# Ranking the product keys one tile ahead, and taking masks and the output bias off TensorE, in an eight-stage Flamingo block

## The chip, the cores and the metric

The kernel runs on one core of a Trainium2 chip. Its time is the device time of one execution in microseconds (us), the median of several executions. The engines of a core run side by side, each in its own order: PE (TensorE: matrix products, its weight loads are PEld), DVE (VectorE), ACT (ScalarE), POOL (GpSimd), and SP (SyncE), which issues most DMA transfers. They wait for one another only through semaphores (`wait_ge`, `then_inc`). PE writes to PSUM, which has eight banks of 2 KB per partition; everything else lies in SBUF.

## The reference

A residual stream `x` of 2 x 1024 tokens with 256 features goes through four layers, each a gated cross-attention to 77 context tokens and a gated feed-forward part. Two kinds of stage matter here.

Layers 1 and 2 attend with 16 heads of 16 features; masked context keys get a large negative number, and the output has a bias:

```python
logits = jnp.einsum('bhqd,bhkd->bhqk', q, k) / jnp.sqrt(jnp.float32(DH))
logits = logits + mask * -1000000000.0           # layer 2: where(mask == 0, -inf)
attn = jax.nn.softmax(logits, axis=-1)
out = jnp.einsum('bhqk,bhkd->bhqd', attn, v)
return out @ Wo + bo                             # x += tanh(gate) * this
```

The feed-forward part of layer 2 looks experts up by product keys. Per token and head (8 heads) it takes the 16 best of 64 similarities on each of two sides, the 16 best sums of a first and a second, and the experts that belong to them:

```python
s1, i1 = jax.lax.top_k(sim[0], K)
s2, i2 = jax.lax.top_k(sim[1], K)
final_scores, pk = jax.lax.top_k(all_scores, K)  # all s1 + s2
hidden = jax.nn.gelu(jnp.einsum('btd,bthkd->bthk', x_norm, wd), approximate=False)
out = jnp.einsum('bthk,bthkd->btd', hidden * jax.nn.relu(final_scores), wu)
```

## The kernel before

The stages run one after another; each processes the 2048 tokens as 16 tiles of 128. No scheduler decides anything: the order on each engine is the order in which its function (`@block.tensor` for PE, `@block.vector` for DVE, `@block.scalar` for ACT) writes its instructions, and semaphore counts tie the engines together.

**Head attention** (`heads_attention`, tiles named `xh_`, run for layer 1 and for layer 2, 32 tiles in all). A tile has 16 x 77 = 1232 scores per token in three banks (462, 462 and 308 columns). For each bank PE first multiplies a row of ones by the mask (`mask_w`, two rows at partitions 0 and 32 that add up to the fp32 mask, L862) and then accumulates the scores on it (L864). DVE takes row maxima (L1061) and subtracts them while it copies the scores to `probs` (L1068); ACT takes the exponential (L989); PE turns the probabilities in ten pieces through the single bank `PT` (L879), ACT copies them out (L997, L1000, L1001); PE multiplies them with the values, chunk by chunk, into windows of two or three heads (L890), after a matmul with zeros has opened the whole bank (L886). DVE normalises, PE turns (L901) and projects (L909) and adds the gated output bias by another matmul with ones (L910); DVE adds the bank to `x` (L1093). The loop is staggered: while tile n is turned and attended, the scores of n+1 are made, and tile n-1 is projected.

**Product keys** (`product_key_experts`, tiles `pk_`, 16 tiles). Instead of gathering experts, the kernel computes all 4096 of them per token and weights them. Per tile: PE turns the row of x (`turn_x`, L1862) and computes similarities (L1875, two fills of a bank); DVE ranks them (`ranks`, then `bounds` for the 16th best sum), builds for every head the scores `value` that reach the bound, zero elsewhere (`values`, L2071 and L2076), and `hot`, a one-hot of the first key's number (`hot_rows`, L2086, eight chunks of 16 tokens in a ring of three); PE turns `number` (L1889) and `value` (L1897, 16 fills) and computes all hidden units (L1883, 8 fills), ACT copies them out (L1993) or takes Gelu (L1979); PE contracts `valueT` with `hot` to the weights (`weights`, L1910, eight chunks in the banks `W`), DVE multiplies `hidden` by them (`weigh`, L2093), PE projects (L1920) and DVE adds the result to x (`leave`, L2099). A *fill* is one pass of 512 columns through a `WORK` bank; the two WORK banks are used in turn, in the order of `tile_fills`.

## Time and profile before

| | |
|---|---|
| median of 3 runs | 3257.48 us (3256.03 to 3263.08) |
| the profiled execution's own time | 3264.96 us |
| its span, first to last instruction | 3263.1 us |
| PE busy | 2726.2 us (84%) |
| DVE busy | 2025.4 us (62%) |
| ACT busy | 1098.1 us (34%) |
| POOL busy | 304.0 us (9%) |
| mean granted TensorE clock | 0.917 |

Busy time is not work at full rate: matmuls are pipelined, and their ends are modelled, so the step from one start to the next tells more than a duration. In the rows below, "x64" at the end of a row of the timeline is a number of like instructions one behind another, the second column is the time from the first's start to the last's end, and the brackets give the idle time before the row and what ended it. An fp32 matmul shows as two instructions, a transpose and an fp32r matmul as one.

### The profile page before, as it was taken

Reading aid. Unit: us, or ns where it says so; the run is one execution under the profiler, and the core shown is the slowest. Engines: PE = TensorE matmul, PEld = TensorE weight load, DVE = VectorE, ACT = ScalarE, POOL = GpSimd, SP = SyncE. Lnnn points to the kernel's source line nnn. Section 1 sums busy time; section 2 is a strip of 40 time slices with the busy share of each in tenths; the row PEclk is TensorE's granted clock in tenths of the full one; section 3 lists DMA queues with packets and bytes.
Section 4 is the critical chain, followed back from the end, with each engine's and each line's share of the span. In section 5 each row is a group of like instructions: output and inputs, shape, how many; then the busy total and the mean of one; then the engine's idle time right before and its main releaser. Section 6 shows DMA issues by size and latency. Waiting matters only on the chain. (4 is left out here: it accounts for less than half of the span.)

```text
span 3263.1 us, 58002 instructions
## 1 busy us (share of the span) xinstructions
PE 2726.2 (84%) x24002; PEld 2294.6 (70%) x24002; DVE 2025.4 (62%) x5524; ACT 1098.1 (34%) x2088; POOL 304.0 (9%) x274
## 2 busy tenths in 40 slices
PE   5998987999499699998999999986884498876994
PEld 4786766999477588888888888875773244446994
DVE  4335446777544667788678877765666466636774
ACT  3222323666243121122211222112322054543663
POOL 0000002443100000000000000000000000002552
PEclk8998987999699799999999999997998588987998
DMA  2000003655200300000000000001001200003664
GB/s 63 1 1 17 1 25 138 212 213 205 78 1 1 136 2 2 2 2 2 2 2 2 2 1 2 2 15 41 1 1 54 92 21 36 22 7 123 207 213 155
DMA packets 59396, 171.14 MB, mean 52 GB/s; under 512 B 14459, under 2 KB 40062, under 8 KB 52734
## 3 DMA queue, kind: packets, MB, share of 16 engines
q0 software_dynamic: 15456, 110.90, 9.8%
q1 hardware_dynamic: 43678, 56.54, 5.2%
q8 instruction: 190, 3.11, 0.4%
q14 instruction: 72, 0.59, 0.1%
HBM read 140.94 MB, written 26.21 MB: 51 GB/s over the span
## 5 line engine op out<-in xcount | busy, mean ns | idle before, releaser
L1652 PE MATMUL ps<-ex_xT,ex_parts 128*115 128x256 f32 (+1 forms) x2760 | 356.7, 286 | 18.9 <-DVE ex_parts L1740 15.5
L1652 PEld LDWEIGHTS ps<-ex_xT,ex_parts 128*115 128x115 f32 (+1 forms) x2760 | 339.2, 186 | 23.5 <-issue 19.3
L1910 PE MATMUL ps<-pk_valueT,pk_hot 128*64 128x32 f32 x8192 | 306.7, 262 | 11.0 <-ACT pk_valueT L1993 11.0
L1910 PEld LDWEIGHTS ps<-pk_valueT,pk_hot 128*64 128x64 f32 x8192 | 304.2, 154 | 14.0 <-ACT pk_valueT L1993 14.0
L1979 ACT ACTIVATE pk_hidden<-ps 128x512 f32<-128x512 f32 x128 | 76.4, 597 | 689.6 <-PE ps L1883 689.6
L1883 PE MATMUL ps<-pk_xT,pk_down 128*128 128x128 f32 x2048 | 249.0, 279 | 6.6 <-ACT pk_valueT L1993 6.6
L1883 PEld LDWEIGHTS ps<-pk_xT,pk_down 128*128 128x128 f32 x2048 | 238.5, 194 | 13.9 <-ACT pk_valueT L1993 12.6
L2583 DVE TENSOR_REDUCE ah_partial<-ps 128x8 f32<-128x1024 f32 (+2 forms) x192 | 178.2, 954 | 112.9 <-PE ps L2457 111.0
L2093 DVE TENSOR_TENSOR pk_hidden<-pk_hidden,ps 128x512 f32<-128x512 f32 x128 | 88.1, 688 | 249.8 <-PE ps L1910 249.8
L1920 PE MATMUL ps<-pk_up,pk_hidden 128*128 128x256 f32 x1024 | 225.3, 381 | 12.6 <-DVE pk_hidden L2093 12.6
L1920 PEld LDWEIGHTS ps<-pk_up,pk_hidden 128*128 128x128 f32 x1024 | 193.7, 190 | 40.2 <-DVE pk_hidden L2093 14.1
L1897 PE MATMUL ps<-g_ident,pk_value 128*128 128x128 f32 x1024 | 162.2, 292 | 60.9 <-DVE pk_value L2076 38.9
L1740 DVE TENSOR_TENSOR ex_parts<-mx_raw,ex_parts 128x690 fp32r<-128x690 f32 (+4 forms) x253 | 203.7, 851 | 4.7 <-ACT ex_parts L1695 3.8
L1897 PEld LDWEIGHTS ps<-g_ident,pk_value 128*128 128x128 f32 x1024 | 131.9, 194 | 90.9 <-DVE pk_value L2076 49.9
L1695 ACT ACTIVATE ex_parts<-mx_raw 128x690 fp32r<-128x690 f32 (+4 forms) x253 | 177.1, 761 | 54.5 <-PEq L137 54.5
L2543 ACT ACTIVATE ah_probs<-ps 128x1024 f32<-128x1024 f32 (+1 forms) x160 | 145.5, 938 | 146.7 <-PE ps L2476 146.3
L1668 PE MATMUL ps<-ex_parts,ex_h_parts 115*128 115x256 f32 (+1 forms) x1380 | 183.3, 282 | 2.7 <-DVE ex_h_parts L1763 2.7
L2076 DVE SCALAR_TENSOR_TENSOR pk_value<-pk_value,pk_least 128x512 f32<-128x512 f32 x256 | 175.4, 748 | 2.3
L1668 PEld LDWEIGHTS ps<-ex_parts,ex_h_parts 115*128 115x128 f32 (+1 forms) x1380 | 172.5, 190 | 3.1 <-DVE ex_h_parts L1763 3.1
L1993 ACT ACTIVATE pk_valueT<-ps 128x512 f32<-128x512 f32 x256 | 146.1, 595 | 73.0 <-PE ps L1897 72.8
L2071 DVE TENSOR_TENSOR pk_value<-pk_best,pk_sims 128x512 f32<-128x512 f32 x256 | 159.4, 685 | 0.0
L2086 DVE TENSOR_TENSOR pk_hot<-pk_numberT,pk_iota 128x1024 f32<-128x1024 f32 x128 | 153.5, 1220 | 0.0
(388 smaller groups left out, 4499.8 us busy)
## 6 DMA issues: line engine op xcount, KB each, us to landing
ex_results<-result SPq DMA_DIRECT2D x32, 256.0 KB, 2.8
q_parts<-ph_qkT SPq DMA_DIRECT2D x12, 512.0 KB, 4.1
ah_q<-q_parts SPq DMA_DIRECT2D x32, 192.0 KB
normal<-rt_rows SPq DMA_DIRECT2D x2, 2048.0 KB, 7.5
pk_down<-in_L_ffn_down SPq DMA_DIRECT2D x1, 4096.0 KB, 18.3
pk_up<-in_L_ffn_up SPq DMA_DIRECT2D x1, 4096.0 KB
ah_k<-k_parts SPq DMA_DIRECT2D x16, 192.0 KB
g_x<-in_x SPq DMA_DIRECT2D x1, 2048.0 KB
```

The costliest lines, as they stand in the source:

```text
L1652: last = nc.tensor.matmul(ps[0:R, bank, j * SLOTS:(j + 1) * SLOTS], parts[:, b % 2, left, w:w + R], xT[:, b % 2, right, k, :], start=(k + ...
L1668: last = nc.tensor.matmul(ps[:, Y + n, 0:D], h_parts[0:R, u % 2, left, j * SLOTS + n * P:j * SLOTS + (n + 1) * P], parts[0:R, b % 2, right ...
L1695: nc.scalar.activation(parts[:, b % 2, 0, start:start + size], raw[:, b % 2, start:start + size], ACT.Copy)\
L1740: nc.vector.tensor_tensor(parts[:, b % 2, 1, start:start + size], raw[:, b % 2, start:start + size], parts[:, b % 2, 0, start:start + size ...
L1883: last = nc.tensor.matmul(ps[:, bank, n * P:(n + 1) * P], down[:, c, 4 * k + n, :], xT[:, t % 2, c, :], start=(c == 0), stop=(c == DC - 1))
L1897: last = nc.tensor.transpose(ps[:, bank, n * P:(n + 1) * P], value[:, half, :, :, 4 * own + n].rearrange("p h a -> p (h a)"), g.ident[:])
L1910: last = nc.tensor.matmul(ps[half * KEYS:(half + 1) * KEYS, W + n % WBUF, i * HALF:(i + 1) * HALF], hot[:, n % RING, i, :], valueT[:, half ...
L1920: last = nc.tensor.matmul(ps[:, Y, 0:D], hidden[:, j, :], up[:, j, :], start=(j == 0), stop=(j == HALF - 1))
L2071: last = nc.vector.tensor_tensor(value[:, half, h], ranked[:, h, 0, :].unsqueeze(2).broadcast_to([P, TOP, HALF]), keys[:, h].unsqueeze(1). ...
L2076: nc.vector.scalar_tensor_tensor(out=part, in0=part, scalar=least[:, h:h + 1], in1=part, op0=ALU.is_ge, op1=ALU.mult).then_inc(value_ready, 1)
L2086: nc.vector.tensor_tensor(hot[:, n % RING], tokens.unsqueeze(2).broadcast_to([P, CHUNK, KEYS]), iota[:].unsqueeze(1).broadcast_to([P, CHUN ...
L2583: return nc.vector.tensor_reduce(partial[:, n % 2, sort, :, p, t], src, AX_X, ALU.max)
```

## The change

Head attention: the mask is no longer multiplied in by PE. `add_mask` on DVE reads a bank of scores, adds the mask (broadcast over heads) and writes `probs` in SBUF; maxima and subtraction then work on `probs`, and a score bank is free for PE after `add_mask` (`masked`) instead of after the subtraction. The matmul with zeros goes: the first chunk of values has a full-width copy, zero outside its two heads (`values_first`, 272 columns), and opens the bank. The matmul with the bias goes: GpSimd adds the gated bias (`bo_gated`) to all 16 tiles of `x` at the start of the stage, and `add_up` waits for that (`x_biased`). The set-up of the matmul operands on DVE goes too.

Product keys: similarities are made two tiles ahead and behind the weights of a tile, ahead of its projection; the ranks of the next tile are spread over DVE's weighing of this one, its bounds follow right behind; the hidden fills alternate with the value fills; three WORK banks instead of two, three W banks instead of four.

```diff
@@ heads_attention @@
-                nc.tensor.matmul(out, ones[:], mask_w[:, n // TB, 0:width, :].rearrange("p h k -> p (h k)"), start=True, stop=False)
...
-                nc.tensor.matmul(ps[:, MIX, 0:NH * V], ones[:], zero_w[:], start=True, stop=False)
-                for c in range(HKC):
+                nc.tensor.matmul(ps[:, MIX, 0:NH * V], probsT[:, n % 2, 0, :], values_first[:, n // TB].rearrange("p h v -> p (h v)"),
+                                 start=True, stop=False)
+                for c in range(1, HKC):
...
-                nc.tensor.matmul(ps[:, OUT, D:2 * D], ones[:], bo_w[:, n // TB, :], start=False, stop=True).then_inc(y_ready, 1)
...
+            pool.wait_ge(xn_ready, TILES)
+            for n in range(TILES):
+                x = tile_of(g.x, n)
+                nc.gpsimd.tensor_tensor(x, x, bo_gated[:, n // TB, :], ALU.add).then_inc(x_biased, 1)
...
+            def add_mask(n, j):
                 dve.wait_ge(scored, 3 * n + j + 1)
                 heads, bank = score_bank(n, j)
+                width = heads.stop - heads.start
+                nc.vector.tensor_tensor(probs[:, n % 2, heads, :], bank.rearrange("p (h k) -> p h k", k=NKEY),
+                                        mask[:, n // TB, :].unsqueeze(1).broadcast_to([P, width, NKEY]), ALU.add).then_inc(masked, 1)
...
             def centre(n):
+                if n >= 2:
+                    dve.wait_ge(pT_psum_ready, 3 * (n - 1))
+                add_mask(n, 0)
+                add_mask(n, 1)
                 row_maxima(n, 0)
                 row_maxima(n, 1)
-                if n >= 2:
-                    dve.wait_ge(pT_psum_ready, 3 * (n - 1))
+                add_mask(n, 2)
                 subtract(n, 0)
                 row_maxima(n, 2)
                 subtract(n, 1)
@@ product_key_experts @@
-        W, WORK, XT, Y = 0, 4, 6, 7
-        WBUF = 4
+        W, WORK, XT, Y = 0, 3, 6, 7
+        WBUF, WORKBUF = 3, 3
...
-            fills = [("hidden", t, k) for k in range(HID_FILLS // 2)]
-            if t < TILES - 1:
-                fills += [("sims", t + 1, j) for j in range(SIM_FILLS)]
-            for k in range(VT_FILLS):
-                fills.append(("value", t, k))
-                if k % 4 == 1:
-                    fills.append(("hidden", t, HID_FILLS // 2 + k // 4))
+            if t == 0:
+                fills = [("hidden", t, k) for k in range(HID_FILLS)] + [("value", t, k) for k in range(VT_FILLS)]
+            else:
+                fills = [("hidden", t, 0)]
+                for k in range(VT_FILLS):
+                    fills.append(("value", t, k))
+                    if k % 2 == 1 and 1 + k // 2 < HID_FILLS - 1:
+                        fills.append(("hidden", t, 1 + k // 2))
+                fills.append(("hidden", t, HID_FILLS - 1))
+            if t + 2 < TILES:
+                fills += [("sims", t + 2, j) for j in range(SIM_FILLS)]
...
                 weights(t)
+                if t + 2 < TILES:
+                    turn_x(t + 2)
+                    similarities(t + 2)
...
+                if t:
+                    leave(t - 1)
+                if more:
+                    first_ranks(t + 1)
                 for k in range(CHUNKS):
                     weigh(CHUNKS * t + k)
                     if k + RING < CHUNKS:
                         hot_rows(CHUNKS * t + k + RING)
+                    if more and k == 1:
+                        second_ranks(t + 1)
+                    if more and k == 2:
+                        first_places(t + 1)
+                    if more and k == 4:
+                        second_places(t + 1)
+                if more:
+                    bounds(t + 1)
```

PE in the loop of the head attention, before, from the third score bank of a tile to its first chunk of values (`mask_w`, `bo_w` and `zero_w` are the three operands named above):

```order
L862 MATMUL ps<-xh_mask_w,xh_ones 128x308
L864 MATMUL ps<-xh_keys,xh_qT 128x308
L879 MATMUL ps<-g_ident,xh_probs 128x128
L879 MATMUL ps<-g_ident,xh_probs 80x128
L909 MATMUL ps<-xh_wo_gated,xh_mixedT 128x256 x2
L910 MATMUL ps<-xh_bo_w,xh_ones 128x256
L850 MATMUL ps<-xh_xT,xh_wq 128x128 x4
L886 MATMUL ps<-xh_zero_w,xh_ones 128x272
L890 MATMUL ps<-xh_values_w,xh_probsT 128x34
```

The same stretch after the change:

```order
L860 MATMUL ps<-xh_keys,xh_qT 128x308
L874 MATMUL ps<-g_ident,xh_probs 128x128
L874 MATMUL ps<-g_ident,xh_probs 80x128
L905 MATMUL ps<-xh_wo_gated,xh_mixedT 128x256 x2
L848 MATMUL ps<-xh_xT,xh_wq 128x128 x4
L881 MATMUL ps<-xh_values_first,xh_probsT 128x272
L886 MATMUL ps<-xh_values_w,xh_probsT 128x51
L886 MATMUL ps<-xh_values_w,xh_probsT 128x34
```

Five instructions per tile go (two more masks stand ahead of the other two banks), and the first chunk becomes 272 columns wide.

PE in the product keys, before, from the projection of one tile into the fills of the next (`pk_down` are the hidden fills, `pk_value` the value fills, `pk_sim_w` the similarities):

```order
L1920 MATMUL ps<-pk_up,pk_hidden 128x256 x32
L1883 MATMUL ps<-pk_xT,pk_down 128x128 x32
L1862 MATMUL ps<-g_ident,pk_row 128x128 x2
L1875 MATMUL ps<-pk_sim_w,pk_xT 128x512 x4
L1889 MATMUL ps<-g_ident,pk_number 128x128
L1897 MATMUL ps<-g_ident,pk_value 128x128 x8
L1883 MATMUL ps<-pk_xT,pk_down 128x128 x8
L1897 MATMUL ps<-g_ident,pk_value 128x128 x16
L1883 MATMUL ps<-pk_xT,pk_down 128x128 x8
L1897 MATMUL ps<-g_ident,pk_value 128x128 x16
```

After the change, from the weights of one tile:

```order
L1919 MATMUL ps<-pk_valueT,pk_hot 64x32 x256
L1871 MATMUL ps<-g_ident,pk_row 128x128 x2
L1884 MATMUL ps<-pk_sim_w,pk_xT 128x512 x4
L1929 MATMUL ps<-pk_up,pk_hidden 128x256 x32
L1892 MATMUL ps<-pk_xT,pk_down 128x128 x8
L1898 MATMUL ps<-g_ident,pk_number 128x128
L1906 MATMUL ps<-g_ident,pk_value 128x128 x8
L1892 MATMUL ps<-pk_xT,pk_down 128x128 x8
L1906 MATMUL ps<-g_ident,pk_value 128x128 x8
L1892 MATMUL ps<-pk_xT,pk_down 128x128 x8
```

Row turn and similarities moved from between the hidden and the value fills to between weights and projection, and hidden fills now stand one by one between pairs of value fills.

DVE in the product keys, before, from the last three weighings of a tile on:

```order
L2093 TENSOR_TENSOR pk_hidden<-pk_hidden,ps 128x32x16 x3
L2019 TENSOR_SCALAR pk_row<-g_x,pk_agg,pk_scale 128x256
L2026 MAX pk_best<-pk_sims 128x8 x16
L2029 MATCH_REPLACE pk_rest<-pk_best,pk_sims 128x64 x16
L2032 MAX pk_best<-pk_rest 128x8 x16
L2034 MAX_INDEX pk_index<-pk_best,pk_sims 128x8 x8
L2037 MAX_INDEX pk_index<-pk_best,pk_rest 128x8 x8
L2041 CAST pk_number<-pk_index 128x128
L2048 TENSOR_TENSOR pk_pairs<-pk_best 128x8x16
```

After the change, from the first three chunks of `hot` on:

```order
L2107 TENSOR_TENSOR pk_hot<-pk_numberT,pk_iota 128x1024 x3
L2038 MAX pk_best<-pk_sims 128x8 x16
L2041 MATCH_REPLACE pk_rest<-pk_best,pk_sims 128x64 x16
L2116 TENSOR_TENSOR pk_hidden<-pk_hidden,ps 128x32x16
L2107 TENSOR_TENSOR pk_hot<-pk_numberT,pk_iota 128x1024
L2116 TENSOR_TENSOR pk_hidden<-pk_hidden,ps 128x32x16
L2107 TENSOR_TENSOR pk_hot<-pk_numberT,pk_iota 128x1024
L2047 MAX pk_best<-pk_rest 128x8 x16
L2116 TENSOR_TENSOR pk_hidden<-pk_hidden,ps 128x32x16
L2107 TENSOR_TENSOR pk_hot<-pk_numberT,pk_iota 128x1024
L2053 MAX_INDEX pk_index<-pk_best,pk_sims 128x8 x8
L2116 TENSOR_TENSOR pk_hidden<-pk_hidden,ps 128x32x16
```

The ranks, which all stood behind the weighing, now stand ahead of it (first ranks) and within it; the second places and the number follow behind the fifth weighing, and the bounds behind the eighth.

## Rows read from the trace of the kernel before

**Rows 1.** Windows: us; busy of PE, PEld, DVE, ACT, POOL; granted clock; DMA.

```profile
303.00:412.00 109.00, 108.04 (x619) 80.86 (x620) 46.06 (x96) 44.67 (x100) 0.00 (x0) 1.00 0.00 1
404.00:430.00 26.00, 26.00 (x130) 18.85 (x130) 9.92 (x21) 8.77 (x20) 0.00 (x0) 0.87 0.00 1
1188.38:2129.68 941.30, 861.86 (x10907) 775.73 (x10906) 717.73 (x2622) 214.87 (x406) 0.00 (x0) 1.00 0.01 2
```

**Rows 2.** Timeline of one tile of head attention, all engines: start, length, work.

```profile
331.91 0.48 PE L862 MATMUL ps<-xh_mask_w,xh_ones 33*128 33x462 f32 x1
...
335.99 0.41 PE L862 MATMUL ps<-xh_mask_w,xh_ones 33*128 33x308 f32 x1
336.10 0.60 ACT L997 ACTIVATE xh_probsT<-ps 128x512 f32<-128x512 f32 x1 [1.17 <-PE ps L879]
336.22 0.63 DVE L1068 TENSOR_TENSOR xh_probs<-ps,xh_row_max 128x462 f32<-128x462 f32 x1
...
336.95 0.38 PE L879 MATMUL ps<-g_ident,xh_probs 128*128 128x128 f32 x2
...
339.53 0.39 PE L886 MATMUL ps<-xh_zero_w,xh_ones 33*128 33x272 f32 x1
...
339.84 2.42 PE L890 MATMUL ps<-xh_values_w,xh_probsT 128*128 128x34 f32 x20
340.15 1.23 ACT L989 ACTIVATE xh_probs<-xh_probs 128x1232 f32<-128x1232 f32 x1
...
342.19 0.48 PE L862 MATMUL ps<-xh_mask_w,xh_ones 33*128 33x462 f32 x1
...
342.60 1.04 PE L864 MATMUL ps<-xh_keys,xh_qT 128*128 128x462 f32 x2
```

**Rows 3.** Groups on POOL at the start of layer 1's attention.

```profile
L122 POOL TENSOR_TENSOR xh_rstd<-xh_power,g_minus_half 128x16 f32<-128x16 f32 x1 | 2.9, 2893 | 5.8 <-DVE xh_power L110 5.8
L968 POOL MEMSET xh_values<- 128x512 f32 x1 | 0.5, 524 | 187.5 <-POOLq L137 187.5
```

**Rows 4.** Timeline of PE, product keys, first and second tile.

```profile
1154.61 19.01 PE L1910 MATMUL ps<-pk_valueT,pk_hot 128*64 128x32 f32 x512 [0.69 <-ACT pk_valueT L1993]
1174.49 14.05 PE L1920 MATMUL ps<-pk_up,pk_hidden 128*128 128x256 f32 x64 [0.87 <-DVE pk_hidden L2093]
1188.38 7.31 PE L1883 MATMUL ps<-pk_xT,pk_down 128*128 128x128 f32 x64
...
1196.89 3.70 PE L1875 MATMUL ps<-pk_sim_w,pk_xT 128*128 128x512 f32 x8 [0.98 <-ACT pk_xT L1962]
...
1201.12 1.17 PE L1897 MATMUL ps<-g_ident,pk_value 128*128 128x128 f32 x8 [0.42 <-DVE pk_value L2076]
...
1206.65 0.71 PE L1897 MATMUL ps<-g_ident,pk_value 128*128 128x128 f32 x4 [0.20 <-ACT pk_valueT L1993]
1207.20 2.00 PE L1883 MATMUL ps<-pk_xT,pk_down 128*128 128x128 f32 x16
...
1221.65 19.20 PE L1910 MATMUL ps<-pk_valueT,pk_hot 128*64 128x32 f32 x512 [0.69 <-ACT pk_valueT L1993]
```

**Rows 5.** Timeline of DVE, product keys, first and second tile.

```profile
1142.95 3.49 DVE L2086 TENSOR_TENSOR pk_hot<-pk_numberT,pk_iota 128x1024 f32<-128x1024 f32 x3
...
1174.58 2.12 DVE L2026 MAX8 pk_best<-pk_sims 128x8 f32<-128x64 f32 x16
...
1179.96 2.13 DVE L2032 MAX8 pk_best<-pk_rest 128x8 f32<-128x64 f32 x16
...
1185.38 0.98 DVE L2048 TENSOR_TENSOR pk_pairs<-pk_best 128x128 f32<-128x128 f32 x7
...
1190.62 2.49 DVE L2071 TENSOR_TENSOR pk_value<-pk_best,pk_sims 128x512 f32<-128x512 f32 x4
...
1211.35 3.49 DVE L2086 TENSOR_TENSOR pk_hot<-pk_numberT,pk_iota 128x1024 f32<-128x1024 f32 x3
...
1226.65 0.69 DVE L2093 TENSOR_TENSOR pk_hidden<-pk_hidden,ps 128x512 f32<-128x512 f32 x1 [0.56 <-PE ps L1910]
```

More of the change, by code:

```diff
@@ L1865, in free_bank @@
             def free_bank(fill):
-                if fill >= 2:
-                    pe.wait_ge(emptied, fill - 1)
-                return WORK + fill % 2
+                if fill >= WORKBUF:
+                    pe.wait_ge(emptied, fill - WORKBUF + 1)
+                return WORK + fill % WORKBUF
             def similarities(t):
@@ L1931, in _ @@
             similarities(0)
+            turn_x(1)
+            similarities(1)
             pe.wait_ge(down_loaded, 16)
@@ L1971, in similarities @@
                     nc.scalar.activation(sims[:, t % 2, j * 8:(j + 1) * 8, :].rearrange("p s k -> p (s k)"),
-                                         ps[:, WORK + fill % 2, :], ACT.Copy).then_inc(emptied, 1)
+                                         ps[:, WORK + fill % WORKBUF, :], ACT.Copy).then_inc(emptied, 1)
             def hidden_units(t, k):
@@ L1978, in hidden_units @@
                 act.wait_ge(filled, fill + 1)
-                nc.scalar.activation(hidden[:, 4 * k:4 * k + 4, :].rearrange("p j n -> p (j n)"), ps[:, WORK + fill % 2, :],
+                nc.scalar.activation(hidden[:, 4 * k:4 * k + 4, :].rearrange("p j n -> p (j n)"), ps[:, WORK + fill % WORKBUF, :],
                                      ACT.Gelu).then_inc(emptied, 1)
@@ L1992, in turned_values @@
                     act.wait_ge(weight_ready, CHUNKS * t)
-                nc.scalar.activation(valueT[:, 4 * k:4 * k + 4, :].rearrange("p j n -> p (j n)"), ps[:, WORK + fill % 2, :], ACT.Copy)\
+                nc.scalar.activation(valueT[:, 4 * k:4 * k + 4, :].rearrange("p j n -> p (j n)"), ps[:, WORK + fill % WORKBUF, :], ACT.Copy)\
                     .then_inc(emptied, 1)
             act.wait_ge(gain_loaded, 16)
-            turned_x(0)
-            similarities(0)
+            for n in range(2):
+                turned_x(n)
+                similarities(n)
             for t in range(TILES):
@@ L2007, in _ @@
                     elif k == 0:
-                        turned_x(t + 1)
-                        similarities(t + 1)
+                        turned_x(t + 2)
+                        similarities(t + 2)
         @block.vector
@@ L2120, in _ @@
             dve.wait_ge(iota_loaded, 16)
-            for t in range(TILES):
-                if t < TILES - 1:
-                    take_row(t + 1)
-                ranks(t)
-                bounds(t)
-                if t:
-                    leave(t - 1)
+            take_row(1)
+            first_ranks(0)
+            second_ranks(0)
+            first_places(0)
+            second_places(0)
+            bounds(0)
+            for t in range(TILES):
+                more = t < TILES - 1
+                if t + 2 < TILES:
+                    take_row(t + 2)
                 for half in range(2):
```

84 lines of the change are left out of this document (40 added, 44 removed).

## The prediction

> **What bounds the kernel now.** I read first the windows of the two loops that the change touches, then one tile of each on the timeline, then DVE beside it. In the head attention PE is busy 108.04 of 109.00 us, DVE 46.06 and ACT 44.67 [rows 1]: the stage is TensorE's, and whatever PE doesn't have to do there comes off the time, as long as nobody else gets late. In the product keys 14 tiles take 941.30 us, 67.24 each; PE is busy 861.86 us, DVE 717.73, so 51.3 us per tile [rows 1]. There the reader is to see two things: PE is the fuller engine, yet it stands still about twelve times a tile in short waits, named in brackets in [rows 4], on two engines that are themselves not full. Durations overlap: the projection lasts 14.05 us and the next row starts 13.89 us after it [rows 4], so each row ends in about 0.16 us that isn't PE's time. I therefore count from start to start, and a bracket costs its number plus 0.16.
>
> **Head attention: what goes.** A mask matmul of 462 columns costs 0.41 us (342.19 to 342.60), that of 308 columns 0.07 less by the durations 0.41 and 0.48 [rows 2], so 0.34: 1.16 us for three. The zero matmul costs 0.31 (339.53 to 339.84) [rows 2]; the bias matmul is of the same kind with 256 instead of 272 columns, and I give it 0.31 too. The first chunk grows from 34 to 272 columns. Its price: the 20 instructions of ten chunks take 2.35 us (339.84 to 342.19), 0.12 each; a 462-column instruction takes (1.04 - 0.16) / 2 = 0.44 [rows 2], so 272 columns 0.26 and the pair of instructions 0.28 more than now. Net 1.16 + 0.62 - 0.28 = 1.50 us per tile.
>
> **Head attention: what becomes late.** Two things. First the bank PT: ACT empties the second piece of turned probabilities at 336.10 + 0.60 = 336.70, and PE wants the bank at 336.95 [rows 2]. The mask matmul of 0.34 that stood between goes, so PE arrives at 336.61 and waits 0.1 to 0.15: 1.37 left. Second DVE. After the change it makes nine passes per tile instead of six. The nearest row is the 462-column pass from PSUM, 0.63 us, 0.56 from start to start [rows 2]. From the second bank of scores on it has eight passes, five of 462 and three of 308 columns, about 4.0 us as an estimate from that row. In a tile of 8.9 us the second bank is ready near 2.9 us, so DVE is done at 7.0, ACT's exponential of 1.23 us [rows 2] at 8.3, and PE wants it at 8.9 + 1.1 = 10.0. Slack 1.7 us: the added masks hide behind PE. DVE would need 5.7 us for what I price at 4.0 before PE waits. Its whole work, some 6.3 us, fits 8.9.
>
> Fifteen of 16 tiles of a layer gain 1.37. At the start of the loop I take back 1.1 per layer: the first exponential comes 0.7 later, since two more passes stand in front of it, and one mask matmul lies in a wait that stays. The last tile gives 0.6. So 15 x 1.37 - 1.1 + 0.6 = 20 per layer, **40 us** for both. The DVE set-up that goes I cost at nothing: PE is waiting for ACT's copies of the values then.
>
> **The bias on GpSimd.** Two small products and 16 additions of 256 columns per layer, and `add_up` waits for them. No row shows such an addition. Below: a fill of 512 columns takes 0.52 us, so 0.26. Above: the power of 16 columns takes 2.9 us [rows 3], 0.18 per column, so 46 us each. I take less than 1 us, as an addition is nearer to the fill than to a power; 18 of them are then done within 18 us of the set-up, and the first `add_up` comes some 25 us behind it. Cost nothing; cover 25 us for three operations. The Trainium skill (GPSIMD Engine Reference, § 8 Key points) speaks against the move: GpSimd shares its SBUF interfaces with VectorE, with contention for VectorE instructions that have two SBUF inputs, as the new `subtract` has; no run here shows it yet. As a mechanism of this kernel it is a rival below.
>
> **Product keys: what goes.** Second tile, from its first hidden fill at 1188.38 [rows 4]. Four hidden fills, turning the row and the wait for `xT` take 8.51 us to 1196.89; that stays, in another place. Similarities and number end with a wait for DVE's values, 0.42 + 0.16 = 0.58. The value phase, 1201.12 to 1221.65, is 20.53 us for 16 value and 4 hidden fills. A value fill alone is 0.50 to 0.55 us (1206.65 to 1207.20; two of them 1.17 - 0.16), a hidden one 2.00 - 0.16 = 1.84, so the work is 8.5 + 7.4 = 15.9 and the waiting 4.6. Weights to projection waits 0.78 to 0.87 + 0.16: 0.94.
>
> With three WORK banks PE needs the bank that was filled three fills ago. ACT takes about 0.2 + 0.6 us after a fill; the shortest cover is two value fills, 1.0 us, and elsewhere a hidden fill of 1.84 stands between. All these waits go, the last too, since a hidden fill now stands between the last value and the weights. The wait for the second half of the values goes if DVE is ahead, the wait before the projection because similarities (4.9 us with their own wait for `xT`) stand in it. 4.6 + 0.58 + 0.94 = 6.1; a hidden fill between value fills costs 0.05 more than in a row of four ((7.31 - 0.16) / 4 = 1.79), which takes 0.15: **6.0 us per tile**, a period of 61.2.
>
> **Is DVE ahead?** Count from the end of the weights of a tile. DVE weighs (0.9), does bounds (1190.62 - 1185.38 less 0.4 for `leave`: 4.8 [rows 5]), the row (0.4) and values (1211.35 - 1190.62 = 20.7 [rows 5]): first half ready at 16.5, second at 26.8. PE does similarities 4.9, projection 13.9, a hidden fill: first value at 20.8, ninth at 32.3. Then 3 chunks of `hot`, 3.5, `leave` and first ranks 5.4 (1174.58 to 1179.96 [rows 5]): 36.1, and the weights start at 42. Slack 4 to 6 us everywhere. Queued behind `leave` is now all of this, but the projection it waits for ended at 18.8.
>
> Within the weights a chunk is 2.36 us, and DVE idles 0.56 of it [rows 5]. Inserted are second ranks, places and number, 1179.96 to 1185.38 = 5.4 us. Laid out chunk by chunk, the critical one is the seventh chunk of `hot`: third weighing and sixth `hot` to 10.7, places to 12.3, fourth weighing to 12.9, `hot` to 14.1, and PE wants it at 14.15. Stall 0.1 at most; the seven idle stretches and the lead of `hot` swallow the rest. If the insertions cost 1 us more, PE stalls 1 us.
>
> **Sum.** In the first tile DVE's values end at 1142.95 [rows 5] as before, PE ends 4 us of weights earlier (now 1154.61 [rows 4]) but has the third tile's similarities behind them: no gain at 1188.38. Fourteen periods give 14 x 6.0 = 84. One set of similarities less behind 1188.38, less the wait that it covered: 4. The last tile: now no similarities cover its ranks, and PE would reach the values at 1195.7 against 1201.1, so 5 us of waiting go there beside the 5 of its fills: 10. **98 us**. Together 138: the profiled execution goes from 3264.96 (span 3263.1) to 3127; the median is 7.5 lower, so **3119**.
>
> **Rivals.**
> - *VectorE late* (0.17). For: the seventh `hot` has no slack. Against: 10 us of idle per tile. If the ranks within the weights, or their semaphore steps, cost 1 to 2 us more, each tile loses that: 3119 + 15 to 30 = 3134 to 3149. GpSimd's additions holding VectorE off would do the same in the attention: 18 x 0.26 to 1 us twice is 9 to 36 us at worst; the rule of § 8 would put it there, 3128 to 3155, and its part of this chance is 0.04.
> - *More than counted* (0.10). One tile of attention in the window 404 to 430 ran at a granted clock of 0.87 [rows 1]; a tile of 10.28 us (331.91 to 342.19 [rows 2]) becomes about 13.4 when the lower level, 1.2 GHz, covers half of it, three times in both layers. A denser PE may lose these 10 us, and value fills at 0.50 give 8: 3100.
> - *GpSimd holds the tiles back* (0.03), the other side. If an addition costs what the power does, 46 us, `add_up` sets the pace: 18 x 46 = 830 us per layer instead of 142, 3119 + 1370 = 4490. It outweighs the gain from (142 + 25 + 69) / 18 = 13 us per addition on.
> - *TensorE's clock* (0.01). Both loops run at full clock, 2.4 GHz [rows 1]. At the lower level the 32 tiles would take up to 8 us more each, + 256: 3375. The loops have fewer waits than before, which speaks against it.
> - *No effect* (0.01): 3257, if the waits only changed their names because DVE were the real limit; 51.3 of 67.24 us says no.
>
> **Numbers.** Forecast 0.68, own range 3102 to 3134. With late VectorE and the larger gain, 3095 to 3148 leaves about 2 in 10 outside. A change under 0.2% can't be told from none here. Faster 0.95 (forecast, late VectorE, larger gain), same 0.01, slower 0.04.
>
> **What would show it.** Attention tile about 8.9 us from start to start, a short wait of PE at the turned probabilities, all 18 GpSimd operations over before the first `add_up`; product-key tile 61.2 us, no brackets within the fills, the only wait left that for `xT`, about 1 us. The prediction is wrong if PE waits for `hot` or for the exponential in every tile, if value fills still wait for ACT, or if a GpSimd addition takes over 2 us.

## The result: 5.5% faster, and more than was forecast

| | before | after |
|---|---|---|
| median beside one another | 3260.28 us (4 runs) | 3087.02 us (4 runs, 3064.11 to 3094.72) |
| ratio, 95% interval | | 0.9452 [0.9392, 0.9511] |
| the same again, later | 3265.81 us (11 runs) | 3071.41 us (6 runs), ratio 0.9404 [0.9380, 0.9428] |
| profiled execution: time, span, granted clock | 3264.96 us, 3263.1 us, 0.917 | 3064.11 us, 3062.3 us, 0.922 |

The forecast was 3119 us, its range 3095 to 3148: the gain was too small by 32 us against the first median, and by 48 us against the second. To find where, I cut both spans at the first matmul of each stage:

| segment of the span (us) | before | after | gain | forecast |
|---|---|---|---|---|
| head attention, layer 1 | 206.9 | 179.0 | 27.9 | 20 |
| head attention, layer 2 | 207.7 | 175.6 | 32.1 | 20 |
| product keys | 1120.8 | 1003.4 | 117.4 | 98 |
| causal attention (`ah_`), not touched | 334.5 | 315.3 | 19.2 | 0 |
| everything else | 1393.2 | 1389.0 | 4.2 | 0 |

So the two changed stages gave 177 us where 138 were forecast, with the same signs and in about the same proportion. The 19 us of the causal attention are not the change's. The windows of that stage (us, busy time of PE, PEld, DVE, ACT, POOL, granted clock, DMA) in the trace of before:

```profile
2568.70:2903.20 334.50, 283.36 (x2509) 144.92 (x2509) 192.50 (x248) 152.97 (x186) 0.00 (x0) 0.84 0.08 27
```

and in that of after, with the windows that answer to [rows 1] above it:

```profile
303.00:412.00 109.00, 104.17 (x692) 87.48 (x692) 73.37 (x157) 55.88 (x119) 0.00 (x0) 0.97 0.00 1
1126.60:1960.80 834.20, 824.11 (x10897) 769.98 (x10896) 708.34 (x2612) 202.93 (x402) 0.00 (x0) 1.00 0.01 2
2387.30:2702.60 315.30, 259.36 (x2483) 135.90 (x2506) 192.50 (x248) 152.55 (x185) 0.00 (x0) 0.91 0.08 29
```

The same work took 334.5 us at a clock of 0.84 and 315.3 us at 0.91. Over the fourteen profiles of this study, in none of which that stage was edited, it lasted from 314.6 us (0.91) to 341.6 us (0.81). The 27 us between them are of the size of the spread between runs of one kernel (after: 3064 to 3095 us in four runs); that is why the experiments below are read by segments, not by total times, where the effect is under 20 us.

The product keys are now full: PE busy 824.11 of 834.20 us over 14 tiles (861.86 of 941.30 in [rows 1]), 59.6 us per tile for 67.24. Thirteen of the 14 periods are 59.6 to 60.0 us, 59.8 in the mean; the last takes 56.1, as no similarities are left to compute. Some rows of one tile of head attention on PE before (start, length, work, idle time before it in brackets):

```profile
333.86 0.38 PE L901 MATMUL ps<-g_ident,xh_mixed 128*128 128x128 f32 x2
334.17 0.48 PE L862 MATMUL ps<-xh_mask_w,xh_ones 33*128 33x462 f32 x1
334.57 1.05 PE L864 MATMUL ps<-xh_keys,xh_qT 128*128 128x154 f32 x4
335.46 0.60 PE L879 MATMUL ps<-g_ident,xh_probs 128*128 128x128 f32 x4
...
337.17 1.03 PE L909 MATMUL ps<-xh_wo_gated,xh_mixedT 128*128 128x256 f32 x4
```

and a tile after, for [rows 2]:

```profile
338.11 1.02 PE L860 MATMUL ps<-xh_keys,xh_qT 128*128 128x462 f32 x2
...
339.62 0.38 PE L897 MATMUL ps<-g_ident,xh_mixed 128*128 128x128 f32 x2
339.84 0.95 PE L860 MATMUL ps<-xh_keys,xh_qT 128*128 128x154 f32 x4
340.62 0.60 PE L874 MATMUL ps<-g_ident,xh_probs 128*128 128x128 f32 x4
...
341.91 0.44 PE L874 MATMUL ps<-g_ident,xh_probs 128*128 128x128 f32 x2 [0.17 <-ACT xh_probsT L1003]
342.19 1.03 PE L905 MATMUL ps<-xh_wo_gated,xh_mixedT 128*128 128x256 f32 x4
343.05 1.05 PE L848 MATMUL ps<-xh_xT,xh_wq 128*128 128x128 f32 x8
343.94 0.62 PE L881 MATMUL ps<-xh_values_first,xh_probsT 128*128 128x272 f32 x2
...
346.33 1.02 PE L860 MATMUL ps<-xh_keys,xh_qT 128*128 128x462 f32 x2
```

A tile is 8.22 us from start to start (338.11 to 346.33), not the forecast 8.9, for 10.28 before. The wait for the bank of turned probabilities is there, 0.17 us. What the forecast does not hold is that instructions that stayed got cheaper: the queries take 0.89 us (343.05 to 343.94), before 1.09 (338.44 to 339.53); the projection 0.86, before 0.96 (337.17 to 338.13); the second bank's scores 0.78, before 0.89 (334.57 to 335.46); the turned rows ahead of them 0.22, before 0.31 (333.86 to 334.17).

The gain of the two attention segments can be added up from the starts of the tiles. Each layer has 13 steady intervals behind its first. 26 intervals at 2.06 us less are 53.6 us; in the kernel before three of them lasted 13.42 us, and none does after, which is 9.4; the first interval became longer, 14.05 to 16.47 us and 14.04 to 15.60, which takes back 4.0; what lies before the first tile and behind the last start gives 1.2. Together 60.

In the second tile of the product keys, PE's timeline has no brackets within the fills (for [rows 4]):

```profile
1168.90 3.70 PE L1884 MATMUL ps<-pk_sim_w,pk_xT 128*128 128x512 f32 x8 [0.72 <-ACT pk_xT L1973]
...
1186.25 1.95 PE L1892 MATMUL ps<-pk_xT,pk_down 128*128 128x128 f32 x16
...
1190.84 1.05 PE L1906 MATMUL ps<-g_ident,pk_value 128*128 128x128 f32 x8
1191.73 2.02 PE L1892 MATMUL ps<-pk_xT,pk_down 128*128 128x128 f32 x16
```

Two value fills take 0.89 us (1190.84 to 1191.73), 0.445 each; the forecast had priced them at 0.53, 16 to a tile.

### The profile page after: what moved, and what is told of

It is laid out like the page before. It is cut to its first block and busy times, and to the rows that moved or that the text cites. A ratio compares the mean times of both kernels' runs of the same rounds, so it can differ in the third digit from the quotient of the medians.

```text
span 3062.3 us, 57839 instructions
## 1 busy us (share of the span) xinstructions
PE 2585.5 (84%) x23817; PEld 2245.4 (73%) x23842; DVE 2054.4 (67%) x5600; ACT 1090.5 (36%) x2088; POOL 327.6 (11%) x310
## 5 line engine op out<-in xcount | busy, mean ns | idle before, releaser
L2621 DVE TENSOR_REDUCE ah_partial<-ps 128x8 f32<-128x1024 f32 (+2 forms) x192 | 178.3, 954 | 95.5 <-PE ps L2495 93.0
L1906 PE MATMUL ps<-g_ident,pk_value 128*128 128x128 f32 x1024 | 138.7, 284 | 11.8 <-DVE pk_value L2097 11.8
L2004 ACT ACTIVATE pk_valueT<-ps 128x512 f32<-128x512 f32 x256 | 137.7, 602 | 15.5 <-PE ps L1906 15.2
```

The costliest lines, as they stand in the source:

```text
L1906: last = nc.tensor.transpose(ps[:, bank, n * P:(n + 1) * P], value[:, half, :, :, 4 * own + n].rearrange("p h a -> p (h a)"), g.ident[:])
L2621: return nc.vector.tensor_reduce(partial[:, n % 2, sort, :, p, t], src, AX_X, ALU.max)
```

## The experiments

The kernels named a1 to a6 start from the kernel before, b1 to c3 from the one after. "Tile" is one tile of head attention from start to start, "period" one of product keys. a3 to a6, b1 to b3 and c1 are single runs; their totals (3241.98, 3292.32, 3219.10, 3241.36, 3134.66, 3082.76, 3073.36 and 3071.11 us) show no effect under 20 us, so tiles, periods and segments are compared.

### Each part by itself

**a1** is before with the head attention of after, **a2** before with its product keys.

> The kernel before with the head attention's part of the change alone (masks by VectorE, output bias by GpSimd, no zero matmul); the product keys are as before. By the forecast's sum this part is worth 40 us: 3260 - 40 = 3220. Theory 1 (the fp32r matmuls made their neighbours dearer, 1.77 us removed plus some 0.6 us of cheaper neighbours per tile, less a 0.2 us wait): 62 us in the two loops and nothing elsewhere, so about 3198; the tile is 8.2 us from start to start. Theory 2 (the two parts help each other, or the gain sat in TensorE's clock in the unchanged stages): the loops give 40 to 62, and the causal attention stage moves by another 0 to 20 us: 3180 to 3220, and then the stage from 2487 us on must be shorter than before at a higher granted clock.

Measured: 3196.41 us (4 runs), ratio 0.9802 [0.9751, 0.9854]. The two segments are 177.8 and 177.4 us, a gain of 59.4; the tile is the same 8.22 us. Theory 1 holds (3198).

> The kernel before with the product keys' part of the change alone (ranks one tile ahead, similarities behind the hot products, three WORK banks); the head attention is as before. By the forecast's sum 98 us: 3260 - 98 = 3162. By the comparison of the traces 116 us: 3144, a period of 59.6 us per tile. If the two parts simply add, this gain and that of the attention alone make 173 to 178 us, and what the kernel after has beyond that is the clock of the causal attention stage, whose segment (416 us before) then varies between runs of one kernel by 10 us or more.

Measured: 3145.62 us (4 runs), ratio 0.9639 [0.9588, 0.9691], segment 1000.9 us, 119.9 less; the period is 59.7 us. That is the 3144 us read from the traces, not the forecast's 3162. The gains in the segments of the two parts add up to 179.3 us where the whole change has 177.4: to within 2 us the parts neither help nor hinder each other. (The ratios multiply to 0.9448 for 0.9452, but their intervals are 0.5% wide on either side.)

### Why the neighbours got cheaper

**a3** leaves the bias matmul out, and with it the bias; the projection's last matmul now ends the group:

```
-  nc.tensor.matmul(ps[:, OUT, D:2 * D], ones[:], bo_w[:, n // TB, :], start=False, stop=True)
```

> The kernel before without the matmul that adds the output bias in the head attention (33 rows, fp32r); the bias is not added at all, everything else is as before. Forecast's pricing: the matmul costs its own 0.31 us from start to start, so a tile goes from 10.28 to 9.97 us and the two loops lose 32 x 0.31 = 10 us. Theory 1 (an fp32r matmul makes its neighbours dearer): the last projection matmul row falls from 0.96 to 0.87 us and the next tile's queries from 1.09 to 0.89, so a tile takes 9.68 us and the loops lose 19 us. The rows of the scores, with their mask matmul still there, stay at 0.88 to 0.89.

PE in one tile:

```profile
336.06 1.03 PE L909 MATMUL ps<-xh_wo_gated,xh_mixedT 128*128 128x256 f32 x4
336.93 1.05 PE L850 MATMUL ps<-xh_xT,xh_wq 128*128 128x128 f32 x8
337.91 0.39 PE L886 MATMUL ps<-xh_zero_w,xh_ones 33*128 33x272 f32 x1
```

The projection is down to 0.87, the queries to 0.98: they still have the zero product behind them, and it costs them the other 0.09. The tile takes 9.76 us (330.82 to 340.58), so one matmul of 0.31 us was worth 0.52. The segments (206.6 and 203.4 us) show only 4.6 us. The 26 steady intervals give 26 x 0.52 = 13.5. Seven of them fell under the lower clock and lasted 11.4 us each, which costs 11.4 in all, where the three of before cost 9.4: 2.0 us lost. Another 4.3 and 1.3 us went behind the start of each layer's last tile (in the first layer the window from 440 to 460 us has a granted clock of 0.82, before 1.00), and 1.0 before the first ones. That leaves 4.9. The tile at full clock is the measure here.

**a4** keeps the 33 rows and changes the number format:

```
-  nc.tensor.matmul(ps[:, OUT, D:2 * D], ones[:], bo_w[:, n // TB, :], ...)
+  nc.tensor.matmul(ps[:, OUT, D:2 * D], one[:], bo_plain[:, n // TB, :], ...)      # fp32, not fp32r
```

> The kernel before with the bias matmul in plain fp32 instead of fp32r, on the same 33 rows; nothing is left out. If it is the change of number format that makes the neighbours dearer: queries 0.89 and project 0.87 us as in the kernel after, while the bias matmul itself takes 0.4 to 0.6 us, a tile about 10.2 us. If it is the 33 rows (a matmul whose weights fill a quarter of the array): queries stay at 1.09 and project at 0.96, and a tile takes 10.4 to 10.6 us.

```profile
335.46 1.03 PE L910 MATMUL ps<-xh_wo_gated,xh_mixedT 128*128 128x256 f32 x4
336.42 0.70 PE L911 MATMUL ps<-xh_bo_plain,xh_one 33*128 33x256 f32 x2
337.04 1.16 PE L851 MATMUL ps<-xh_xT,xh_wq 128*128 128x128 f32 x8
338.13 0.39 PE L887 MATMUL ps<-xh_zero_w,xh_ones 33*128 33x272 f32 x1
```

Projection 0.96, queries 1.09, as before; the tile takes 10.60 us (330.20 to 340.80), since the matmul itself now costs 0.62 (segments 222.1 and 222.6 us). It is not the format; that it is the rows, a5 has to show.

**a5** gives all five small matmuls 128 rows:

```
-  zero, one = st.sb("zero", [P, 1]), st.sb("one", [33, P])
-  ones, mask_w = st.sb("ones", [33, P], F32R), st.sb("mask_w", [33, B, HPB, NKEY], F32R)
-  bo_w, zero_w = st.sb("bo_w", [33, B, D], F32R), st.sb("zero_w", [33, NH * V], F32R)
+  zero, one = st.sb("zero", [P, 1]), st.sb("one", [P, P])
+  ones, mask_w = st.sb("ones", [P, P], F32R), st.sb("mask_w", [P, B, HPB, NKEY], F32R)
+  bo_w, zero_w = st.sb("bo_w", [P, B, D], F32R), st.sb("zero_w", [P, NH * V], F32R)
```

> The kernel before with its five fp32r matmuls per attention tile (three masks, bias, zero) laid out on 128 rows instead of 33, the added rows being zeros; no matmul is taken away and none moves. If an instruction on 33 rows makes the instructions ahead of it and behind it dearer: queries fall from 1.09 to 0.89, project from 0.96 to 0.87, scores from 0.88 to 0.78, and a tile from 10.28 to about 9.5 us, with all five matmuls still there. If it is the number format: nothing changes, 10.28 us. If the cost of a matmul grows with its rows, the five rows of 0.31 to 0.41 us get longer, and a tile takes over 10.28 us.

Measured: 3219.10 us in one run (before beside it 3262.58), and segments of 179.5 and 178.3 us: 56.8 us of the 60.0 that the whole attention part of the change gives. (The total shows less, 43.5 us: the causal attention of this run took 341.6 us.) A tile takes 8.64 us, 0.9 less than the 9.5 expected: the mask costs 0.29 for 0.40 us and the queries 0.81, less than the 0.89 that they take with no bias matmul before them. 26 intervals at 1.64 us less are 43 us, and the three slow tiles of before, which are missing here too, 9. PE and its weight loads in a5 (start, length, work):

```profile
339.48 0.19 PEld L910 LDWEIGHTS ps<-xh_bo_w,xh_ones 128*128 128x128 f32 x1
339.50 0.47 PE L910 MATMUL ps<-xh_bo_w,xh_ones 128*128 128x256 f32 x1
339.69 0.98 PEld L850 LDWEIGHTS ps<-xh_xT,xh_wq 128*128 128x128 f32 x8
339.81 1.06 PE L850 MATMUL ps<-xh_xT,xh_wq 128*128 128x128 f32 x8
```

and the same place in the kernel before:

```profile
338.12 0.18 PEld L910 LDWEIGHTS ps<-xh_bo_w,xh_ones 33*128 33x128 f32 x1 [0.33 <-issue]
338.13 0.38 PE L910 MATMUL ps<-xh_bo_w,xh_ones 33*128 33x256 f32 x1
338.44 0.97 PEld L850 LDWEIGHTS ps<-xh_xT,xh_wq 128*128 128x128 f32 x8
338.44 1.16 PE L850 MATMUL ps<-xh_xT,xh_wq 128*128 128x128 f32 x8
```

The reader is to compare the load of the queries' first weights with its matmul. In a5 it starts at 339.69, 0.12 us ahead, while the bias matmul still runs. Behind the 33 rows it starts at 338.44 together with its matmul: nothing ran ahead, and the 0.1 us lies open. The load of the 33 rows themselves doesn't run ahead either: PEld stands idle for 0.33 us in front of it. The Trainium skill (TensorE: Matmul & The Clock Gate, LDWEIGHTS) says that a load's time goes by its columns and not by its rows; the rows agree (0.18 and 0.19 us). The same page of the Trainium skill (Step-by-step: what each phase is for) lets a load be pulled ahead of running matmuls when it goes to other row groups or to a background buffer. In these rows the load of the queries' weights is pulled ahead of a matmul on 128 rows (0.12 us) and not of one on 33.

**a6** finds the row count at which it happens, with five counts in one kernel:

```
+  rows = (64, 65, 96)[j]                       # masks of the three banks
+  nc.tensor.matmul(out, ones[0:rows], mask_w[0:rows, ...
+  ... ones[0:80], bo_w[0:80, ...               # bias
+  ... ones[0:33], zero_w[0:33], ...            # zero product
```

> The kernel before with the five fp32r matmuls of an attention tile on different numbers of rows in one kernel: the masks of the three banks on 64, 65 and 96, the bias on 80, the zero product on 33 (the rows added are zeros; nothing is left out). Known on both sides, in us from start to start, for 33 and 128 rows: the scores behind a mask 0.88 and 0.78, the turned rows ahead of one 0.31 and 0.14, or 0.53 and 0.36, the mask 0.40 and 0.29, 0.34 and 0.22; project ahead of the bias 0.96 and 0.68, queries behind it 1.09 and 0.81; L890 behind the zero product 2.35 and 2.14. Theory 1 (up to half of the array's rows and the load doesn't run ahead, more and it does): the mask on 64 rows reads like 33, those on 65 and 96 like 128, and so does the bias; the tile takes about 9.2 us. Theory 2 (a threshold at 33 to 64, or a smooth growth): 64 rows already read like 128, tile 8.9 us, or all values lie between. Theory 3 (it is not the rows but the zeros in the added operand, or the allocation): all read like 128 rows, the zero product on 33 too, 8.64 us.

```profile
334.31 0.39 PE L863 MATMUL ps<-xh_mask_w,xh_ones 96*128 96x308 f32 x1
334.54 0.68 PE L865 MATMUL ps<-xh_keys,xh_qT 128*128 128x308 f32 x2
...
335.52 1.03 PE L910 MATMUL ps<-xh_wo_gated,xh_mixedT 128*128 128x256 f32 x4
336.20 0.47 PE L911 MATMUL ps<-xh_bo_w,xh_ones 80*128 80x256 f32 x1
...
340.16 0.47 PE L863 MATMUL ps<-xh_mask_w,xh_ones 64*128 64x462 f32 x1
340.56 1.04 PE L865 MATMUL ps<-xh_keys,xh_qT 128*128 128x462 f32 x2
341.44 0.38 PE L843 MATMUL ps<-g_ident,xh_xn 128*128 128x128 f32 x2
...
342.09 0.38 PE L902 MATMUL ps<-g_ident,xh_mixed 128*128 128x128 f32 x2
342.23 0.46 PE L863 MATMUL ps<-xh_mask_w,xh_ones 65*128 65x462 f32 x1
```

The mask on 64 rows costs 0.40 us, and the scores behind it 0.88, as with 33. The mask on 65 costs 0.30, the turned rows ahead of it 0.14, as with 128; the projection ahead of 80 rows takes 0.68, the mask on 96 rows 0.23. Between 64 and 65 rows lies the step; theory 1 holds (tile 9.35 us at full clock, expected 9.2; 13 of the 26 steady intervals fell under the lower clock and last 11.0).

**c1** tests the other reading, that any change in the number of rows costs this. It is after, with the last chunk of probabilities and values (80 rows) on 128:

```
-  w = P if c < HKC - 1 else HK_LAST
+  w = P
```

> The kernel after with the last of the ten chunks of probabilities and values on 128 rows instead of 80 (48 rows of zeros), in the head attention. If only few rows keep a weight load from running ahead (33 did, 80 don't): nothing changes, the tile stays at 8.22 us. If every change of the number of rows does it, the two neighbours of this one instruction get 0.1 us cheaper each: a tile of 8.0 us, 6 us over both layers, and the load of the scores' first weights starts about 0.11 us ahead of its matmul instead of 0.03.

Measured: segments 178.9 and 176.6 us, tile 8.21 us (330.68 to 338.89). No change: 80 rows do no harm. So it isn't every change of the number of rows, and the 6 us that I had put on it are not there.

Nor is it every instruction on few rows. At the end of each layer no queries are left, and in the kernel before the zero product follows right behind the bias matmul, 33 rows behind 33:

```profile
454.07 0.18 PEld L910 LDWEIGHTS ps<-xh_bo_w,xh_ones 33*128 33x128 f32 x1 [0.33 <-issue]
454.07 0.39 PE L910 MATMUL ps<-xh_bo_w,xh_ones 33*128 33x256 f32 x1
454.18 0.19 PEld L886 LDWEIGHTS ps<-xh_zero_w,xh_ones 33*128 33x128 f32 x1
454.30 0.28 PE L886 MATMUL ps<-xh_zero_w,xh_ones 33*128 33x272 f32 x1
```

Here the zero product's load does run ahead, by 0.12 us, and the bias matmul costs 0.23 us instead of 0.31 (all four such places in the trace agree). In a6, with the bias on 80 rows at that place and the zero product on 33, it doesn't (load and matmul both at 447.54), and the bias costs 0.40. What costs is the step from over 64 rows to 64 or fewer and the step back, not the few rows as such.

The slow tiles go the same way. Of the 26 steady intervals, the five kernels with few-row matmuls in the attention (before, a2, a3, a4, a6) have 3, 2, 7, 9 and 13 under the lower clock, the nine without have none. It does not go by how many steps a tile has (a6 has two of the five short matmuls left at 64 or fewer rows, and the most slow tiles); why, no run shows.

### Why a removed wait in the product keys was worth more than its bracket

**b1** is after with `WBUF, WORKBUF = 3, 2`.

> The kernel after with two WORK banks instead of three for the fills of the product keys; order and everything else as after. The forecast let all waits within the fills go because of the third bank. If that is so, a value fill that follows a value fill waits for ACT again, by the old rows 0.3 to 0.6 us plus 0.16 for eight pairs per tile: 3 to 5 us per tile, a period of 63 to 65 us. If the new order alone (a hidden fill behind each pair of value fills) did it: the second fill of each pair still finds its bank emptied, and the period stays within 1 us of 59.6. In either case the price of a fill without a wait shows whether the weight load lies exposed behind a wait: a fill behind a bracket then costs more than its bracket and 0.45.

Measured: 3134.66 us in one run, segment 1061.9 us, period 63.8 us. Of the 7.4 us that a tile gained (67.24 to 59.8), the new order is worth 3.4 and the third bank 4.0. PE and PEld in b1:

```profile
1191.89 0.52 PEld L1906 LDWEIGHTS ps<-g_ident,pk_value 128*128 128x128 f32 x4
1192.00 0.60 PE L1906 MATMUL ps<-g_ident,pk_value 128*128 128x128 f32 x4
...
1192.85 0.52 PEld L1906 LDWEIGHTS ps<-g_ident,pk_value 128*128 128x128 f32 x4 [0.44 <-ACT pk_hidden L1990]
1192.86 0.71 PE L1906 MATMUL ps<-g_ident,pk_value 128*128 128x128 f32 x4 [0.25 <-ACT pk_hidden L1990]
```

The next row starts at 1193.40. Two fills with a wait between them take 1.40 us, two without 0.89 (in after): a bracket of 0.25 costs 0.51. Besides the 0.16 of the row's end there is a load that doesn't run ahead: the fill behind the wait starts its load 0.01 us before its matmul and takes 0.54 us, the other starts it 0.11 us before. In the kernel before half of the value fills stood behind a wait, and the rows from which I read the price, 0.55 (1206.65 to 1207.20) and 0.505 as the mean of two, began with one. A fill without a wait was there too, behind a hidden fill:

```profile
1204.41 0.60 PE L1897 MATMUL ps<-g_ident,pk_value 128*128 128x128 f32 x4
```

0.60 - 0.16 = 0.44 us, the price that holds after the change. The sign is the same as in the attention, a weight load that starts with its matmul; here a semaphore goes with it, there a step in the number of rows.

### What is left, and a combined version

**b2** holds GpSimd's additions back: `pool.wait_ge(centred, 3)` ahead of them.

> The kernel after with GpSimd's 16 additions of the output bias held back until the first tile's last subtraction is done, so that they run beside the loop and not beside the first tile. Theory 1 (GpSimd's additions hold VectorE off in instructions with two SBUF inputs: 0.63 became 2.23 us once in the first layer, 1.02 became 1.69 in the second): PE's wait for the first exponential falls from 5.41 to about 3.8 us in the first layer, by about 1 us in the second, and the same slow subtraction shows up once or twice in the second tile, where PE doesn't wait. Theory 2 (the first exponential is late only because three passes of VectorE more stand in front of it): the wait stays at 5.4 us. Time over all: 0 to 3 us less, too little for the clock of the whole execution.

In after, DVE's first subtraction fell into the additions (L977, 16 in 10.97 us from 291.59), and PE waited for what follows:

```profile
300.83 2.23 DVE L1083 TENSOR_TENSOR xh_probs<-xh_probs,xh_row_max 128x462 f32<-128x462 f32 x1
...
305.69 1.12 PE L874 MATMUL ps<-g_ident,xh_probs 128*128 128x128 f32 x4 [5.41 <-ACT xh_probs L995]
```

In b2 the same subtraction takes 0.63 us, and the wait is 3.81:

```profile
299.23 0.63 DVE L1084 TENSOR_TENSOR xh_probs<-xh_probs,xh_row_max 128x462 f32<-128x462 f32 x1
...
302.50 1.12 PE L874 MATMUL ps<-g_ident,xh_probs 128*128 128x128 f32 x4 [3.81 <-ACT xh_probs L996]
...
307.46 1.26 DVE L1084 TENSOR_TENSOR xh_probs<-xh_probs,xh_row_max 128x462 f32<-128x462 f32 x1
```

How long the additions hold VectorE off depends on how they fall: the unchanged kernel, run again as c3, waited 4.85 and 4.62 us. In this pair it is theory 1 to the number: 1.60 us less, 1.04 less in the second layer (4.86 to 3.82), and the slow subtraction (1.26 us) stands in the second tile, where it costs PE 0.3 us at most (that interval lasts 8.54 us in the first layer and 8.36 in the second, all others 8.22). The additions of the mask, which read PSUM and one tile of SBUF, were not slowed (0.64 us for 462 columns). It doesn't show in the segments, which are longer than in after (181.9 and 180.8 us). The first intervals are 1.1 and 0.8 us shorter (15.33 for 16.47, 14.82 for 15.60), but from the start of the last tile to the end of the segment it takes 33.9 us twice, for 30.1 and 28.3 in after; the granted clock there was 0.68 from 420 to 440 us, in after 0.89. The unchanged kernel, run again, also has 34.0 and 31.5 there (its segments are 181.7 and 179.0), so what is lost there need not be the edit's; c2 with the same edit has 180.7 twice.

**b3** turns row t + 2 ahead of the last chunk of the weights.

> The kernel after with the row of tile t + 2 turned ahead of the last chunk of the weights instead of behind it, so that ACT copies it while PE writes the last chunk. The wait of 0.72 us for xT goes (1.15 us with its surroundings): the period falls from 59.6 to 58.5 to 58.7 us, the stage by 13 to 15 us. If VectorE, not PE, has set the pace by then, its idle time of 138 us over the stage says where: PE then waits as long for the hot products or the weights (L2116), and the period stays at 59.6.

Measured: the wait is gone (L1884 has no idle time left), segment 993.8 us, 9.6 less, period 59.2 against 59.8. That is 0.6 per tile where 0.9 to 1.1 were expected: the last chunk takes 2.53 us, 0.15 more than the 2.38 of a chunk before; the two turned rows now stand between the `hot` products, and why that costs is not shown.

**c2** has the edits of c1 and b2 and turns row t + 2 ahead of all weights; **c3** is after again, on the same chip.

> The kernel after with three edits: the last chunk on 128 rows, GpSimd's additions behind the first tile's subtractions, and the product keys' row t + 2 turned ahead of all weights of tile t (not between its last two chunks, where the turn cost 0.17 us twice). Attention 6 us if the rows of the last chunk matter, first tiles 2.6 us, keys 0.8 us per tile (period 59.8 to 59.0, 58.9 if the turn is cheaper there), 12 us: 20 us less than the kernel after, ratio to before 0.940 against its 0.946. If TensorE's clock in the unchanged stages takes it back, the segments of the changed stages are still shorter by that much.

> The kernel after, unchanged, beside the one before and the combined one on the same chip. If the spread of its earlier runs (3064 to 3095 us) is TensorE's clock in the stage of causal attention, which no edit touches, then this profile repeats the changed stages within 2 us (179.0, 175.6 and 1003.4 us) and differs in that stage (314.1 us) by up to 20 us.

| | c2 | c3 |
|---|---|---|
| median of 6 | 3067.93 us (3056.20 to 3091.94) | 3071.41 us (3063.81 to 3075.18) |
| ratio to before, 95% interval | 0.9404 [0.9370, 0.9439] | 0.9404 [0.9380, 0.9428] |
| head attention, both layers | 180.7, 180.7 us | 181.7, 179.0 us |
| product keys | 989.2 us | 1001.8 us |
| causal attention, granted clock | 323.7 us at 0.87 | 318.8 us at 0.89 |

The keys give their 12.6 us (12 expected, period 58.9), the attention nothing (6 and 2.6 were expected). The whole is 3.5 us faster where 20 were expected, which can't be told from after: the clock of the untouched stage took 5 us of it in the profiled pair, and its spread covers the rest. c3 repeats the changed stages within 3.4 us, more than the 2 us that I had allowed. (The expectation's 314.1 us for the causal attention ends 1.2 us earlier than the segment here, 315.3.)

## Why the prediction was wrong, step by step

Which instructions and waits would go was right at each step. The prices of two terms were not, and in both the same thing was left out: a weight load that starts only with its matmul, where it could run ahead.

- **"15 x 1.37 - 1.1 + 0.6 = 20 per layer"** was 28 and 32. The removed instructions did cost 1.15 + 0.62 = 1.77 us. *Mis-sized is "Net 1.16 + 0.62 - 0.28 = 1.50 us per tile"*: a tile gained 2.06. The values, with the wide first chunk, take 2.39 us (343.94 to 346.33) where they took 2.35 behind the zero product, so the growth and a relieved neighbour cancel (the forecast charged 0.28). The other neighbours of the short instructions became 0.61 cheaper, and the place of the wait 0.28 dearer: 1.77 - 0.04 + 0.61 - 0.28 = 2.06. a3 to a6 show that it is the steps to 64 or fewer rows and back, which the forecast put at nothing, and a5 that 1.64 of the 2.06 us come without removing or moving anything.
- **The wait for the bank**: forecast 0.1 to 0.15, measured 0.17. **VectorE's slack**: right, PE did not wait for the exponential in the steady tiles.
- **"At the start of the loop I take back 1.1 per layer"** was too little: PE's first wait grew by 4.2 us (1.21 to 5.41) in the first layer and 3.6 (1.22 to 4.86) in the second, 1.6 and 1.0 of it by GpSimd's additions (b2). What the first tile saves elsewhere is in the intervals: 2.4 and 1.6 us longer. The 10 us of lower clock that the rival counted in both loops did go: the three tiles of 13.42 us held 9.4 of them, and after the first tile none is slow any more. Without them the two layers gave 50.6 us, so without the clock the forecast's sum was short by 10.6 us.
- **"The bias on GpSimd ... Cost nothing"**: an addition took 0.69 us in the first layer and 0.75 in the second (I took under 1), all were done before the first `add_up`. The rule of GpSimd and VectorE (the Trainium skill, GPSIMD Engine Reference, § 8 Key points) is borne out by the first tile's subtractions, at 1.6 and 1.0 us per layer, not at the 9 to 36 us of the rival.
- **"6.0 us per tile, a period of 61.2"**: *mis-sized is the value fill, "0.50 to 0.55 us"*. At 0.445 instead of 0.53 it is 16 x 0.085 = 1.4 us, all that lies between 61.2 and the steady 59.8. Nothing was wrong with which waits would go: within the fills none is left.
- **"84 + 4 + 10 = 98"**: the 14 periods gave 107.1 (941.30 - 834.20): 7.4 each, and some 3.7 more in the one without similarities. Behind the start of the last tile's hidden fills it was 10.7, before the first period's start 0.4 lost: 117.4.
- **DVE ahead**: right; PE's idle time in front of the projection is 1.6 us over the whole stage, and none in front of the weights is put down to `hot`. DVE itself still waits 138 us for PE (249.8 before).
- The rival *more than counted* (3100) was on the right side and named two things that came true: the slow tiles, 9.4 us for its 10, and cheaper value fills, at 0.445 instead of its 0.50, so 20 us for its 8. The cheaper neighbours in the attention it did not have. The median of after, 3087 or 3071, lay below the range.

Open is what makes the step at 64 rows, and what the rest of its price is: by a5 a short matmul between wide ones costs 1.64 / 5 = 0.33 us more than the same on 128 rows, and the two loads that lie open, its own and the next one's, make some 0.23 of that (an estimate from the 0.11 to 0.12 us by which a load otherwise runs ahead). Open too is why tiles fell under the lower clock only where such matmuls stand.

## What to carry to other kernels

Price a wait on TensorE as its bracket plus what stands behind it with its weights unloaded: here 0.26 us more than the bracket. Read the price of a fill where no wait stands before it. Before moving a rank-1 product such as a mask or a bias to another engine, look whether it stands on 64 rows or fewer between wide ones: giving it 128 rows with zeros gave 57 of the 60 us here, 43 of them in the steady tiles at full clock and 9 by slow tiles that did not come. Where several such products are needed, those that stand next to one another pay the step once; only the pair at the end of each layer shows it here, no run was arranged so.

## What the hardware showed that I had not expected

- A matmul on 33 or 64 rows among others on 128: 0.31 us for 256 columns, and its neighbours pay 0.09 to 0.11 us each (a3); its own load and the next start with their matmuls. Behind 65, 80 or 128 rows the next load starts 0.12 to 0.22 us ahead, and 462 columns take 0.29 to 0.30 us from start to start for 0.40. Behind 33 rows another matmul on 33 has its load 0.12 us ahead, and the first costs 0.23 us for 256 columns.
- GpSimd adds two 128 x 256 fp32 tiles in 0.69 to 0.75 us; beside it a VectorE subtraction with both inputs in SBUF took 1.26 to 2.23 us for 0.63.
- The causal attention, unchanged, took 314.6 us at a granted clock of 0.91 and 341.6 at 0.81: 27 us, which is more than several of the effects measured here.
